# Experts over half of the tokens with the second attention's first steps among them, and an earlier start of the first keys

**Trace summary.** One profiled execution on the slowest core, in us unless ns is written; L12 is line 12 of the kernel. 1 busy time (PEld: TensorE's weight loads), 2 busy tenths in 40 slices (PEclk: granted clock), 3 DMA queues, 4 the chain that ended last, 5 costly groups with the idle time before them and its releaser, 6 DMA issues.

```text
span 1201.9 us, 34212 instructions
## 1 busy us (share of the span) xinstructions
PE 1078.0 (90%) x14130; PEld 810.2 (67%) x14130; DVE 841.7 (70%) x1770; ACT 781.3 (65%) x1174; POOL 628.8 (52%) x565
## 2 busy tenths in 40 slices
PE   4699999999999996879898899999999999997954
PEld 1267787777877773448796377777777777775523
DVE  6778888888888836473114788888888888825477
ACT  2268887888878775243343478878888788675445
POOL 5947777677776601123210967777777777410000
PEclk9689999999999998579899699999999999996556
DMA  4745455554555440011310545554455544300000
GB/s 138 177 102 136 123 142 138 132 132 123 144 136 132 105 111 1 2 45 33 103 45 19 144 110 133 143 139 129 123 133 140 141 127 126 85 5 1 1 1 18
DMA packets 143452, 117.69 MB, mean 98 GB/s; under 512 B 47577, under 2 KB 128705, under 8 KB 143297
## 3 DMA queue, kind: packets, MB, share of 16 engines
q1 hardware_dynamic: 143296, 115.51, 36.8%
HBM read 33.08 MB, written 0.52 MB: 28 GB/s over the span
## 4 chain that ended last, share of the span: by engine, by line
PE 66%; DVE 22%; ACT 4%; issue 3%; DMA 1%; POOL 1%; SPq 1%; ACTq 0%; DVEq 0%; POOLq 0%
PE ps L441 14%; PE ps L456 13%; PE ps L468 12%; DVE row_max L762 9%; PE ps L422 6%; PE ps L416 5%; PE ps L1253 4%; PE ps L1241 3%; DVE max_parts L772 2%; DVE q_cur L779 1%; PE ps L483 1%; PE ps L1514 1%; ACT probs L680 1%; PE ps L405 1%; SPq L321 1%
## 5 line engine op out<-in xcount | busy, mean ns | idle before, releaser
L762 DVE TENSOR_REDUCE row_max<-ps 128x1 f32<-128x401 f32 (+1 forms) x1024 | 554.6, 571 | 141.6 <-PE ps L441 125.4
L680 ACT ACTIVATE probs<-ps 128x1024 f32<-128x1024 f32 (+1 forms) x416 | 418.0, 1025 | 108.4 <-PE ps L456 98.9
L441 PE MATMUL ps<-arena,q_max 96*128 96x401 bf16 (+1 forms) x1024 | 328.2, 347 | 16.8 <-DVE row_max L762 7.9
L456 PE MATMUL ps<-q_cur,arena 112*128 112x128 bf16 (+1 forms) x3328 | 255.7, 220 | 7.9 <-ACT probs L680 5.1
L456 PEld LDWEIGHTS ps<-q_cur,arena 112*128 112x128 bf16 (+1 forms) x3328 | 218.7, 99 | 41.7 <-ACT probs L680 7.3
L468 PE MATMUL ps<-probs,v_sb 128*18 128x128 f32 x6656 | 212.6, 274 | 0.0
L468 PEld LDWEIGHTS ps<-probs,v_sb 128*18 128x18 f32 x6656 | 168.3, 98 | 37.3 <-issue 28.8
L854 POOL TENSOR_TENSOR k_rest<-k_rest,k_parts 128x512 f32<-128x512 f32 (+1 forms) x128 | 133.2, 1041 | 102.5 <-ACT k_rest L664 102.5
L441 PEld LDWEIGHTS ps<-arena,q_max 96*128 96x128 bf16 x1024 | 95.9, 100 | 116.2 <-DVE row_max L762 53.5
L694 POOL TENSOR_TENSOR ctx_r<-ctxT,ctx_r 128x512 fp32r<-128x512 f32 x84 | 107.6, 1281 | 123.5 <-ACT ctx_r L688 123.5
L422 PE MATMUL ps<-w_v,ctxT 128*128 128x128 f32 (+1 forms) x832 | 130.8, 280 | 0.0
(11 more groups left out here) (247 smaller groups left out, 1088.4 us busy)
## 6 DMA issues: line engine op xcount, KB each, us to landing
arena<-k_parts SPq DMA_DIRECT2D x576, 128.0 KB, 2.6
ctxT<-in_ctx SPq DMA_DIRECT2D x96, 256.0 KB, 2.8
arena<-in_w SPq DMA_DIRECT2D x16, 256.0 KB, 2.9
arena<-k_parts SPq DMA_DIRECT2D x192, 16.2 KB, 1.9
q_compact<-q_parts SPq DMA_DIRECT2D x24, 128.0 KB, 2.4
ctxT<-in_ctx SPq DMA_DIRECT2D x32, 32.5 KB, 2.6
x_tok<-in_x SPq DMA_DIRECT2D x1, 512.0 KB, 4.4
out<-x_tok SPq DMA_DIRECT2D x8, 64.0 KB, 1.5
```

What stands on the lines that cost most here:

```text
L441: nc.tensor.matmul(ps[:, max_bank(b, u, banks), 0:n], q_max[b.par][:, p, :, :], k_stack[b.par][0:QROWS, p, c0:c0 + n], start=True, stop=Tr ...
L456: last = nc.tensor.matmul(SC[buf_of(b, t)][0:KT[t], p // 4, 128 * (p % 4):128 * (p % 4) + 128], k_stack[b.par][:, p, 128 * t:128 * t + KT[ ...
L680: nc.scalar.activation(probs[0:KT[t], pbuf(b, t), :].rearrange("k (a c) -> k a c", a=2), SC[buf_of(b, t)][0:KT[t], :, :], ACT.Exp).then_in ...
L762: nc.vector.tensor_reduce(row_max[:, j, p:p + 1], ps[:, max_bank(b, u, banks), 0:MAX_PART[j][1]], axis=AX.X, op=ALU.max).then_inc(s_red, 1)
```

**Old kernel.**

| | before |
|---|---|
| time, median of 3 runs | 1200.05 us (1200.03 to 1200.88) |
| the profiled execution: time, span | 1204.07 us, 1201.9 us |
| TensorE matmuls busy, share of the span | 1078.0 us, 90% |
| DVE busy | 841.7 us, 70% |
| ScalarE busy | 781.3 us, 65% |
| GpSimd busy | 628.8 us, 52% |
| granted TensorE clock, mean | 0.913 of full speed |
| maxima matmuls, 1,024 in all | 328.2 us busy |
| their reductions on DVE, 1,024 in all | 554.6 us busy, 571 ns each |

**Reference program.**

```python
x = x + cross(0, layernorm(x), ctx_1024)              # softmax(q k / sqrt(8)) v, then an output projection
x = x + linear_attention(layernorm(x))                # causal, with normalised and squared q and k
x = x + experts(layernorm(x))                         # 8 experts, gelu(x W1 + b1) W2 + b2, weights of the top 2 gates
x = x + cross(1, layernorm(x), ctx_1024, mask)        # tokens with mask 1 get no addition
x = x + gaussian_attention(layernorm(x))              # scores -soft * (pos - mean)**2 within a batch
x = x + quantised_ffn(layernorm(x))                   # 8-bit rows, ternary weights, depthwise convolution, silu
```

**Modification.** The experts take all eight experts for the first 512 tokens, then all eight for the second 512, so there are again 16 steps, and each weight is loaded twice. w_1 of the next step is issued ahead of b_1 and w_2 of the present one; GpSimd splits w_1 in each step from the third on. Expert buffers move from the arena into v_sb, probs and o_raw. Within the steps stand the second attention's keys of batches 0 and 1, its values of batch 0, layer norm, queries and their transfer for the first 512 tokens, and in the last four steps the 32 maxima of batch 0. The query work of the second 512 tokens goes into batches 1 to 5 of that attention. The units of maxima done ahead grow by 3 per batch, up to 10. At the start the first key and query weights are loaded through ScalarE's queue, constants and the bias addition of both attentions come later, and half of the rows of ones are written by ScalarE. In the Gaussian attention the two sets of factor rows (17 and 96) become one of 113.

```diff
+        def begun(b):
+            return min(EARLY, 3 * b.number) if 0 <= b.number < B - 1 else 0
...
-            start = b.number == 0
-            units = (2 * k, 2 * k + 1) if start and k < EARLY else (EARLY + k,)
+            first, more = begun(b), max(begun(b + 1) - begun(b), 0)
+            units = (first + 2 * k, first + 2 * k + 1) if k < more else (first + more + k,)
...
+                e.dma_start(q_compact[slot:QROWS:SLOTS, :, half], q_parts[:, Q_SLOT[slot], half]).then_inc(d_qc[g], 16)
+        def act_compact(ac):
+            ac.wait_ge(s_qs, 3)
+            compact(ac, 0)
...
+                    if L and b.number == 4:
+                        pe_q(pe, 1, 1, bank=PREP)
                     maxima(1)
...
                             pe_heads_x(pe, b2 - 2)
+                    if L and b.number == 3:
+                        pe.wait_ge(s_x, nth_pair(b2 - 2))
+                        pe_ln(pe, LN_OF["x1"], 1, bank=PREP)
                     maxima(31)
...
+        def act_ones(ac, part):
+            n = HALF // 2
+            start = HALF + n * part
+            nc.scalar.activation(arena[QROWS:SROWS, start:start + n], zero_col[QROWS:SROWS, 0:1].broadcast_to([MROWS, n]),
+                                 ACT.Copy, bias=ONES_BF).then_inc(s_ones_odd, 1)
...
             def pair(b2, first, last):
                 for b in (b2, b2 + 1):
                     for t in range(NKT):
+                        if L and b.number == 4 and t == 0:
+                            act_xnT(ac, LN_OF["x1"], 1, bank=PREP)
                         act_exp(ac, b, t)
+                        if L and b.number == 1 and t == 12:
+                            act_std(ac, LN_OF["x1"], 1)
+                        if L and b.number == 4 and t == 0:
+                            act_q(ac, 1, 1, bank=PREP)
...
         def dve_xattn(v, L):
             b0 = Bt(L, 0, 0)
-            for g in range(2):
-                half = slice(NTOK // 2 * g, NTOK // 2 * g + NTOK // 2)
-                v.wait_ge(s_qf, 2 * L + g + 1)
-                v_link(v, nc.vector.tensor_copy(q_parts[:, 0, half], q_full[:, half]))
-                v_link(v, nc.vector.tensor_tensor(q_rest[:, half], q_full[:, half], q_parts[:, 0, half], ALU.subtract))
-                v_link(v, nc.vector.tensor_copy(q_parts[:, 1, half], q_rest[:, half]))
-                nc.vector.tensor_tensor(q_parts[:, 2, half], q_rest[:, half], q_parts[:, 1, half], ALU.subtract).then_inc(s_qs, 1)
-            for u in range(UNITS):
-                dve_red(v, b0, u, banks=AHEAD_BANKS)
-            dve_mpart(v, b0)
-            dve_mrow(v, b0)
-            dve_bias(v, LN_OF[f"x{L}"], b_o[L])
+            if L == 0:
+                dve_qparts(v, 0, 0)
+                dve_normed(v, 0, 1)
+                dve_qparts(v, 0, 1)
+                dve_wkr(v, 0)
+                for u in range(UNITS):
+                    dve_red(v, b0, u, banks=AHEAD_BANKS)
+                dve_mpart(v, b0)
+                dve_mrow(v, b0)
             def pair(b2, first, last):
                 for b in (b2, b2 + 1):
                     for k in range(UNITS):
-                        if k == UNITS - EARLY and (b + 1).exists():
-                            dve_mpart(v, b + 1)
                         if k == UNITS - 1:
                             if (b + 1).exists():
                                 dve_mrow(v, b + 1)
                             if not first:
                                 (dve_x if b.off else dve_norm)(v, b2 - 2)
+                            if b.number == 2:
+                                dve_bias(v, LN_OF[f"x{L}"], b_o[L])
+                        if L and b.number == 1 and k == 12:
+                            dve_stats(v, 1)
+                        if L and b.number == 2 and k == 12:
+                            dve_normed(v, LN_OF["x1"], 1)
+                        if L and b.number == 4 and k in (4, 10, 16, 22):
+                            dve_qparts(v, 1, 1, (4, 10, 16, 22).index(k))
                         for n, u in units_at(b, k):
                             dve_red(v, n, u)
+                            if u == UNITS - 1:
+                                dve_mpart(v, n)
...
-        def pool_ones(po, L, n):
-            nc.gpsimd.memset(arena[QROWS:SROWS, n * HALF:n * HALF + HALF], ONES_BF).then_inc(s_ones, 1)
-            po.wait_ge(s_ones, 2 * L + n + 1)
+        def pool_ones(po, L):
+            nc.gpsimd.memset(arena[QROWS:SROWS, 0:HALF], ONES_BF).then_inc(s_ones, 1)
+            po.wait_ge(s_ones, L + 1)
...
-                pool_split(po, b0 + 1, j)
-            pool_qcur(po, b0)
-            pool_qmax(po, b0 + 1)
+            if L == 0:
+                po.wait_ge(d_qc[0], 16 * SLOTS)
+                po.wait_ge(s_k3, nth(4, b0, 3))
+                pool_qmax(po, b0)
+                for j in range(NCH):
+                    pool_split(po, b0 + 1, j)
+                pool_qcur(po, b0)
+                pool_qmax(po, b0 + 1)
+            else:
+                po.wait_ge(m_up, 4 * STEPS)
...
+            def first_layer(s):
+                e, n = s % E_, s % 2
+                if s < 2:
+                    sp.wait_ge(g_arena, 1)
+                wait(sp, m_w, s - 1)
+                sp.dma_start(w_1[n], at(flat1, e * (D * HID), D * HID).rearrange("(c h) -> c h", h=HID)).then_inc(d_w1[n], 16)
+            first_layer(0)
+            for s in range(STEPS):
+                e, n = s % E_, s % 2
+                if s + 1 < STEPS:
+                    first_layer(s + 1)
+                wait(sp, m_dn, s - 1)
+                sp.dma_start(b_1[n][:, :], at(flatb, e * HID, HID).rearrange("(h c) -> h c", c=HC)).then_inc(d_exp[n], 16)
+                sp.dma_start(w_2[n], at(flat2, e * (D * HID), D * HID).rearrange("(h c f) -> h c f", h=128, c=HC)).then_inc(d_exp[n], 16)
+                if 4 <= s < 4 + NCH:
                     sp.wait_ge(g_b2, 1)
+                    sp_stack(sp, Bt(1, 0, 0), s - 4)
+                if 12 <= s < 12 + NCH:
+                    sp_stack(sp, Bt(1, 0, 1), s - 12)
+                if s == 9:
                     for j in range(NCH):
...
+            b0 = Bt(1, 0, 0)
+            def up(s):
+                half, n = s // E_, s % 2
+                pe.wait_ge(m_w, s + 1)
+                if s % E_ == 0:
                     pe.wait_ge(m_x, half + 1)
                 for c in range(HC):
+                    wait(pe, m_h, 4 * (s - 1) + c + 1)
+                    for k, (w, x) in enumerate(((1, 0), (0, 1), (0, 0))):
                         last = nc.tensor.matmul(ps[:, UP + c, :], w_1r[n][:, w, 128 * c:128 * c + 128],
+                                                x_r[:, x, 512 * half:512 * half + 512], start=(k == 0), stop=(k == 2))
                     last.then_inc(m_up, 1)
+                    if s >= MAX_FROM:
+                        pe_max(pe, b0, 8 * (s - MAX_FROM) + c, banks=(2, 3))
+            def down(s):
+                n = s % 2
+                pe.wait_ge(m_h, 4 * (s + 1))
+                pe.wait_ge(d_exp[n], 32 * (s // 2) + 32)
+                wait(pe, m_y, s - 1)
                 for t in range(4):
                     for c in range(HC):
+                        last = nc.tensor.matmul(ps[:, n, 128 * t:128 * t + 128], hT[n][:, c, 128 * t:128 * t + 128],
                                                 w_2[n][:, c, :], start=(c == 0), stop=(c == HC - 1))
...
+                    if t == 3:
+                        last.then_inc(m_dn, 1)
+                    if MAX_FROM <= s + 1 < STEPS:
+                        pe_max(pe, b0, 8 * (s + 1 - MAX_FROM) + 4 + t, banks=(2, 3))
+                    if s == STEPS - 1 and t == 1:
+                        pe_mrow(pe, b0)
+            def keys_and_values(s):
+                if s in (2, 3):
+                    pe.wait_ge(m_y, 1)
+                    pe_K(pe, b0, s, s)
+                if s in (4, 5):
+                    pe.wait_ge(s_kf, nth(4, b0, s - 2))
+                    pe_V(pe, b0, s - 4, s - 2)
+                if s == 6:
+                    for j in (2, 3):
+                        pe.wait_ge(s_V, nth(4, b0, j - 2))
+                        pe_V(pe, b0, j, j)
+                if s in (7, 8):
+                    pe.wait_ge(s_V, nth(4, b0, s - 5))
+                    pe_K(pe, b0 + 1, s - 7, s - 5)
+                if s in (9, 10):
+                    pe.wait_ge(s_kf, nth(4, b0 + 1, s - 8))
+                    pe_K(pe, b0 + 1, s - 7, 3)
+            for s in range(STEPS):
...
+                if s == E_ + 1:
+                    pe.wait_ge(s_kf, nth(4, b0 + 1, 0))
+                    pe_ln(pe, LN_OF["x1"], 0, bank=2)
+                if s:
+                    down(s - 1)
+                if s == E_ + 1:
+                    pe_q(pe, 1, 0, bank=2)
+                keys_and_values(s)
+            down(STEPS - 1)
...
+            for s in range(STEPS):
+                n = s % 2
+                ac.wait_ge(d_exp[n], 32 * (s // 2) + 32)
+                for c in range(HC):
```

(184 more changed lines are left out.)

299 lines of the change are left out of this document (115 added, 184 removed).

**Predicted.** Three engines waiting in turn were taken to bound the kernel where the change acts, a full TensorE the attention loops. Gains of 24 + 12 + 2 - 3 + 2 = 37 us gave 1163 us, range 1149 to 1178 us.

**Outcome.** Run time went down by 0.55%.

| | before | after |
|---|---|---|
| time, median of 6 runs | 1200.35 us (1199.72 to 1202.57) | 1193.99 us (1189.83 to 1196.93) |
| ratio to before, 95% interval | | 0.9945 (0.9924 to 0.9966) |
| profiled execution: time, span | 1204.07 us, 1201.9 us | 1193.61 us, 1191.8 us |
| granted TensorE clock, mean | 0.913 | 0.931 |

The change is faster by 0.55%, some 6 us; forecast were 37. Executions more than 1.5% above the fastest of their kernel are left out of all ratios; in a later run one execution of 3513 us is among them. Stretch by stretch the two profiled spans differ far more than in sum. The marks are DVE's writes of a batch's negative row maxima into the stacked queries (q_cur), one per batch, and the first up projection; "batch 0" is the time from its own write to the next batch's.

What follows compares the result with a forecast made beforehand.

Steps and rivals of the forecast that it cites:

- The late query work costs 3 us: Batches 1 to 5 of the second attention: about 2 us on TensorE and 5 us on DVE added, 3 us back.
- The later bias addition: At the start: moving the bias addition later was counted within the 12 us gained there.
- The maxima spread evenly over the first batches give 2 us: First attention batches: smoother maxima, and a busier TensorE before them, gain 2 us.
- The joined rows and the earlier table load give 2 us: Gaussian attention: one joined set of factor rows and an earlier table load gain 2 us together.
- The second attention starts 24 us earlier: Experts to second attention: 46 us of waits and slow matmuls removed, 22 us off for added work and waits, net 24.
- The start gains 12 us: Program start: 5.91 us cast leaves the head of DVE's queue, first maxima come earlier, bias addition later; 12 us gained.
- GpSimd paces every expert step at 9 us: Experts: GpSimd's w_1 and key splitting makes steps 9 instead of 6.3 us, giving about 1207 us; slower had chance 0.03.

**Why the prediction was wrong.**

The main cause of the measured 6 us is the joining of the Gaussian attention's factor rows. Put alone into the kernel before, it took the time from 1201.41 to 1190.54 us (ratio 0.9899, 0.9851 to 0.9947), no less than the whole change (0.9945, 0.9924 to 0.9966). The rest of the change adds nothing that can be measured: in the profiled executions its earlier starts won 21.4 us, and the two attention loops, batch 0 included, lost 25.6 us. Of the 37 us forecast, the gains were taken too large at the start and at the second attention, and the price of what went into the loops was far too small; that the sum is still a gain is owed to a term of 2 us that measured 14.

- *The late query work costs 3 us.* This is the step that failed most. It was priced by its own length, 2 us on TensorE and 5 us on DVE; batches 1 to 14 of the second attention grew by 24.8 us. With DVE's share of that work left out they took 363.8 instead of 373.9 us, and the time was 1185.45 us (0.9864, 0.9820 to 0.9908). The maxima go through two PSUM banks (TensorE's output memory), so a long DVE operation between two row maxima stops TensorE: four normalised tiles took 3.65 us beside GpSimd's work instead of 1.12 us, and TensorE waited 2.6 us behind them. With the late normalisation and splitting left out, batches 2 and 4 lost 4.4 and 4.0 us.
- *The later bias addition* was counted as a gain of the start, with no price where it went. There, 1.23 us of DVE stopped TensorE for 2.0 us, and the clock fell to 1.2 GHz for 10.2 us behind it; with the addition left out the batch took 26.5 instead of 32.3 us (29.1 and 30.5 us in two other runs with the addition at this place, with 3.4 and 6.8 us at 1.2 GHz).
- *The maxima spread evenly over the first batches give 2 us.* They made batch 0 of the first attention shorter (26.22 against 31.46 and 28.68 us in two runs with the old lead), but the maxima of the next batch then end late, and a short DVE operation finds TensorE with little else to do. With the old lead the same batch of 32.3 us took 26.3 us. Batches 0 to 14 together took 385.0 us with the spread and 381.3 with the old lead, so nothing was gained.
- *The transfers of the late queries* had no term at all. SyncE's queue waits for them ahead of the key stacks: with the wait moved one batch on, batch 4 of the second attention fell from 35.4 to 30.8 us, and batch 6 rose by 5.0 us.
- *The joined rows and the earlier table load give 2 us.* This term was mis-sized: the last stages lost 14.3 us. Before, TensorE was shown as busy for all of 1105 to 1125 us at a granted clock of 1.2 GHz, its products over 17 and 96 rows 0.54 us apart; with 113 rows they came 0.43 us apart, and then the clock rose to 2.4 GHz for some 20 us. The rows at hand, a full TensorE at half clock, were not read as a limit that the change touches. Which property of the 113-row products lets the clock rise was not tried. The Trainium skill ("TensorE: Matmul & The Clock Gate", "What's actually happening") says that the throttled clock is the default and that activity releases it; 20 us of an engine that the profile calls wholly busy, at 1.2 GHz, do not fit that in its plain sense, and the measurement decides. The ends of matmuls are modelled in the profile, so gaps inside the 0.54 us may not be seen there.
- *The second attention starts 24 us earlier.* It was 13.4 us, from the first up projection to the first scores (150.8 us before, 137.4 after). The gap of some 36 us between the experts and the scores went as foretold, and the wait for w_1 too, but the experts ended 22 us later, where 14 were forecast (22 us of added work, less 8 of waits and slow matmuls). TensorE's new waits were 9.5 us in their second half alone, where 2 to 3 in all were forecast.
- *The start gains 12 us.* It gained 2.1 us up to the write of the first row maxima. Batch 0, which no longer holds the bias addition, gained 6.3 us more, but with the old lead only 1.0. The first maxima could have run from 28.25 us, but TensorE's queue put keys and values ahead of them until 35.3.
- *GpSimd paces every expert step at 9 us*, the way to the other side, which would have added 45 us to the experts, did not happen: of TensorE's 9.5 us of waits in the second half, GpSimd ended 2.1.

With the bias addition and DVE's late work left out, the late transfers one batch later and the old lead of the maxima, the second attention's batches 1 to 14 took 355.8 us (373.9 after the change, 349.1 before), and the time was 1184.87 us (0.9852, 0.9791 to 0.9914). That shows these four as the cause of most of the loss in this loop. It is not the 1163 us forecast, as the gains at the start and at the second attention stay smaller than foretold. Between equal stretches of code the executions differ by up to 7 us (222.8 to 229.7 us from one attention to the other), so small differences of the total are not read here.

**What to carry to other kernels.**

An engine that takes its work in program order, with 20% of idle time in a full loop, has room only for pieces as short as the slack between two buffers; price an insertion by how long the bottleneck engine stands still and by the clock that it loses afterwards, not by the operation's length. Ask also what waits behind a new wait in a transfer queue. And where the bottleneck engine is full at half its clock, look there first: here a small change of its operands gave 10.9 us, and moving a whole stage nothing that could be measured.

**What the runs showed of the hardware.**

- Products over 17 and 96 rows in turn, 512 columns wide, started 0.54 us apart at 1.2 GHz, products over 113 rows 0.43 us apart, and in the profiled executions only with the latter did the granted clock rise to 2.4 GHz while the products ran (0.71 and 1.00 in two stretches of 10 us with this alone changed, 0.50 in both before).
- A stretch in which TensorE was busy for 1.45 of 3 us was followed by 10.2 us at 1.2 GHz; with the old lead of the maxima and the same DVE operation the clock stayed at 2.4 GHz. In the runs where it fell there, the batch took 29.1, 30.5 and 32.3 us with 3.4, 6.8 and 10.2 us at 1.2 GHz; where it did not fall, 26.3 and 26.5 us with one of the two causes gone, 25.4 with neither.
- DVE's normalisation of a 128x128 tile took 0.28 us with GpSimd idle and 0.91 us, the mean of four, beside GpSimd's tensor operations.
